# A new order of the instructions on every engine of an eight-core graph-attention kernel

**Trace summary.** The page is one execution under the profiler, slowest core; times in us unless marked ns, Lnnn a source line. Parts: engine busy times, 40 slices in busy tenths (PEclk is TensorE's granted clock), DMA queues, the critical chain, the costliest instruction groups (busy, mean ns, idle before and its releaser), DMA issues.

```text
span 138.6 us, 2540 instructions; the slowest of 8 cores (137.3 to 138.6 us)
## 1 busy us (share of the span) xinstructions
PE 128.5 (93%) x810; PEld 101.1 (73%) x810; DVE 90.8 (65%) x245; ACT 87.9 (63%) x220; POOL 82.7 (60%) x116
## 2 busy tenths in 40 slices
PE   4989989999999999999999999999999977994891
PEld 1344674433868988989999989999999656883660
DVE  2208445995763765698355794876848977659773
ACT  7264169988899997499634887448837547331320
POOL 2300346999407647674956788899888894354600
PEclk9999996899999999999999999999999999999998
DMA  3899998000000000000000000000000020001004
GB/s 78 137 317 304 328 287 320 15 0 0 5 0 5 0 0 0 2 0 0 5 0 0 7 0 0 0 0 7 0 0 0 0 80 0 0 0 76 0 2 151
DMA packets 3004, 7.37 MB, mean 53 GB/s; under 512 B 432, under 2 KB 816, under 8 KB 2864
## 3 DMA queue, kind: packets, MB, share of 16 engines
q1 hardware_dynamic: 2992, 7.22, 17.2%
HBM read 6.17 MB, written 1.05 MB: 52 GB/s over the span
## 4 chain that ended last, share of the span: by engine, by line
PE 68%; POOL 9%; DMA 8%; SPq 4%; DVE 3%; ACT 3%; issue 3%; ACTq 0%; POOLq 0%
PE ps L1175 62%; DMA xa<-in_all 8%; PE ps L1312 3%; SPq L385 1%; PE ps L1395 1%; POOL lend L493 1%; POOL h_lo L458 1%; POOL wo L514 1%; POOL late L481 1%; POOL late L486 1%; PE ps L1270 1%; POOL lend L514 1%; SPq L367 1%; ACT h L987 1%; PE ps L1436 1%
## 5 line engine op out<-in xcount | busy, mean ns | idle before, releaser
L458 POOL TENSOR_TENSOR h_lo<-lend,h_hi 128x512 fp32r<-128x512 f32 x12 | 15.5, 1301 | 5.2 <-ACT h_hi L1006 5.2
L1175 PE MATMUL ps<-lend,ht_full 128*128 128x512 f32 x32 | 16.1, 642 | 0.0
L1175 PE MATMUL ps<-wo_hi,h_hi 128*128 128x256 f32 x48 | 14.1, 294 | 0.0
L951 ACT ACTIVATE lend<-ps 128x512 f32<-128x512 f32 x16 | 9.4, 598 | 7.2 <-PE ps L1175 7.0
L502 POOL TENSOR_TENSOR lend<-lend,zr 128x512 f32<-128x512 f32 x8 | 8.2, 1039 | 8.7 <-DVE zr L697 8.7
L1175 PE MATMUL ps<-wo_hi,h_lo 128*128 128x256 f32 x48 | 13.4, 279 | 0.0
L1175 PE MATMUL ps<-wo_lo,h_hi 128*128 128x256 f32 x48 | 13.4, 278 | 0.0
L974 ACT ACTIVATE lend<-lend,zm 128x128 f32<-128x128 f32 x32 | 12.4, 392 | 0.8 <-DVE zm L692 0.5
L465 POOL TENSOR_SCALAR lend<-lend 128x512 f32<-128x512 f32 x16 | 9.9, 625 | 4.0 <-ACT lend L951 3.7
L1175 PEld LDWEIGHTS ps<-lend,ht_full 128*128 128x128 f32 x32 | 6.2, 207 | 7.5 <-issue 6.8
L686 DVE SCALAR_TENSOR_TENSOR lend<-lend,ps 128x512 f32<-128x512 f32 x12 | 8.1, 683 | 5.0 <-POOL lend L465 5.0
(11 more groups left out here) (193 smaller groups left out, 396.6 us busy)
## 6 DMA issues: line engine op xcount, KB each, us to landing
lend<-in_all SPq DMA_DIRECT2D x4, 512.0 KB, 8.5
xa<-in_all SPq DMA_DIRECT2D x4, 256.0 KB, 10.6
wo<-in_all SPq DMA_DIRECT2D x1, 1024.0 KB, 13.3
rows_bc<-in_all SPq DMA_DIRECT2D x1, 768.0 KB, 14.7
out<-res SPq DMA_DIRECT2D x3, 256.0 KB, 2.1
l1w_sb<-in_all SPq DMA_DIRECT2D x1, 512.0 KB, 15.4
ffn_sb<-in_all SPq DMA_DIRECT2D x1, 512.0 KB, 15.9
out<-res SPq DMA_DIRECT2D x2, 128.0 KB, 1.7
```

The lines of the kernel that those rows point to most:

```text
L458: pool.tensor_tensor(h2_lo[:, u, :, :].rearrange("p c n -> p (c n)"), h2v[u % 2][:, :], h2_hi[:, u, :, :].rearrange("p c n -> p (c n)").bi ...
L951: act.activation(h2e[u % 2][:, :], ps[:, H2_BANK[p.k][u], :], ACT.Exp).then_inc(S["heads_exp"], 1)
L1175: return pe.matmul(out_, lhs, rhs, start=start, stop=stop)
```

**Starting point.**

| | value |
|---|---|
| two timed runs | 140.89 and 158.16 us (median 149.52) |
| profiled execution: time, span of the slowest core | 140.7 us, 138.6 us |
| spans of the eight cores | 137.3 to 138.6 us |
| TensorE busy | 128.5 us, 93% of the span, 810 matmuls |
| VectorE, ScalarE, GpSimd busy | 90.8, 87.9, 82.7 us |
| chain that ended last | TensorE 68%, GpSimd 9%, DMA 8% of the span |

**Reference program.**

```python
def gat_heads(x, adj, W, a):                 # W: [H, F, O], a: [H, 2 O]
    Wh = einsum('bnf,hfo->bhno', x, W)
    f1 = einsum('bhno,ho->bhn', Wh, a[:, :O]); f2 = einsum('bhno,ho->bhn', Wh, a[:, O:])
    e = leaky(f1[..., :, None] + f2[..., None, :], 0.01)
    attn = softmax(where(adj > 0, e, -1e9), axis=-1)
    return einsum('bhnm,bhmo->bhno', attn, Wh)

h = relu(layernorm(x))
g = elu(gat_heads(h, adj, W_heads, a_heads))          # 4 heads, 256 -> 4 x 256
o = elu(gat_heads(concat_heads(g), adj, W_out, a_out))  # 1 head, 1024 -> 256
y = relu(o @ w1 + b1) @ w2 + b2 + o
x = x + layernorm(y) * gamma + beta
h = relu(layernorm(x))
x = x + deg * (h @ Wi.T + b) + adj @ (h @ Wj.T)
```

**Change tried.** The same steps stand in another order in the lists of GpSimd, VectorE, ScalarE and TensorE; the list of loads and stores is as before. Splits of weights (`out_low`, `ffn_low`, `heads_low(1)`, `out_high(3)`) stand later, between steps of the pairs. `h2_early` of pair 0 goes by graph. The PSUM bank tables are new, and with them every `bank_free`. The 30 warming matmuls are distributed anew. Cut to the beginnings of the lists, two tables, and the end of TensorE's list:

```diff
-GH_BANK = ((1, 2, 3, 5,), (1, 5, 4, 0,), (4, 2, 3, 6,), (4, 6, 0, 5,))
+GH_BANK = ((1, 2, 3, 5,), (2, 7, 0, 7,), (2, 5, 7, 0,), (4, 3, 7, 6,))
-H2_BANK = ((4, 3, 6, 0,), (1, 3, 7, 5,), (7, 0, 5, 1,), (1, 0, 2, 6,))
+H2_BANK = ((4, 1, 5, 3,), (2, 0, 3, 1,), (5, 6, 7, 5,), (3, 0, 5, 4,))
...
@@ gpsimd
-            rstd1(pair(0)); rstd1(pair(1)); rstd1(pair(2)); out_low(0); out_low(1); out_low(2); out_low(3); h_low(pair(2)); ffn_low(0); ffn_low(1)
-            rstd1(pair(3)); soft(pair(0), 0); soft(pair(0), 1); h_low(pair(3)); soft(pair(1), 0); soft(pair(1), 1); soft(pair(2), 0)
+            rstd1(pair(0)); rstd1(pair(1)); rstd1(pair(2)); rstd1(pair(3)); soft(pair(0), 0); soft(pair(0), 1); h_low(pair(2)); soft(pair(1), 0)
+            elu_less(pair(0), 0); out_low(0); elu_less(pair(0), 1); soft(pair(1), 1); out_low(1); elu_less(pair(0), 2); soft(pair(2), 0)
+            soft(pair(2), 1); elu_less(pair(0), 3); elu_less(pair(1), 0); out_low(2); ffn_low(0); h_low(pair(3)); soft(pair(3), 0)
+            elu_less(pair(1), 1); h2_low(pair(1), 0); elu_less(pair(1), 2); h2_low(pair(1), 1); out_low(3); ffn_low(1); elu_less(pair(1), 3)
...
@@ vector
-            selectors(); norm1_stats(pair(0)); norm1_var(pair(0)); heads_low(0); heads_low(1); wv_odd(pair(0), 1); norm1_stats(pair(1)); adj_rows()
-            norm1_var(pair(1)); adj_cast(); norm1_stats(pair(2)); degree(); mask_cast(); norm1_var(pair(2)); wv_odd(pair(0), 3); wa_copy()
-            deg_weights(); f_rows_split(pair(0)); l1w_low(); soft_max(pair(0), 0); norm1_stats(pair(3)); soft_max(pair(0), 1); norm1_var(pair(3))
+            norm1_stats(pair(0)); norm1_var(pair(0)); wv_odd(pair(0), 1); selectors(); norm1_stats(pair(1)); adj_cast(); norm1_var(pair(1))
+            norm1_stats(pair(2)); mask_cast(); norm1_var(pair(2)); wa_copy(); adj_rows(); f_rows_split(pair(0)); f_rows_split(pair(1)); degree()
+            norm1_stats(pair(3)); soft_max(pair(0), 0); norm1_var(pair(3)); soft_max(pair(0), 1); heads_low(0); soft_sum(pair(0), 0)
...
@@ scalar
-            row_selectors(); norm1(pair(0)); ht_copy(pair(0)); heads_high(0); heads_high(1); wv_even(pair(0), 0); wv_even(pair(0), 2); norm1(pair(1))
-            norm1(pair(2)); ht_copy(pair(1)); out_high(0); out_high(1); out_high(2); out_high(3); l1w_high(); h_high(pair(2)); ffn_high()
+            norm1(pair(0)); ht_copy(pair(0)); wv_even(pair(0), 0); heads_high(0); heads_high(1); row_selectors(); norm1(pair(1)); norm1(pair(2))
+            ht_copy(pair(1)); wv_even(pair(0), 2); out_high(0); out_high(1); out_high(2); h_high(pair(2)); ht_copy(pair(2)); l1w_high()
...
@@ tensor
-            warm(16, 0); h_transposes(pair(0)); warm(4, 1); wv_unit(pair(0), 0); wv_unit(pair(0), 1); wv_unit(pair(0), 2); heads_products(0)
-            wv_unit(pair(0), 3); heads_products(1); heads_products(2); h_transposes(pair(1)); heads_products(3); h_transposes(pair(2))
-            score_rows(pair(0), bank_free=(("ht_copied", 0, 1),)); wv_unit(pair(1), 0, bank_free=(("wv_even", 0, 1),))
+            warm(15, 0); h_transposes(pair(0)); warm(4, 1); wv_unit(pair(0), 0); wv_unit(pair(0), 1); wv_unit(pair(0), 2); heads_products(0)
+            heads_products(1); wv_unit(pair(0), 3); heads_products(2); heads_products(3); warm(1, 6); h_transposes(pair(1)); score_rows(pair(0))
+            score_rows(pair(1), bank_free=(("ht_copied", 0, 1),)); h_transposes(pair(2), bank_free=(("wv_even", 0, 1),))
...
-            mixed_low(pair(3), 0); mixed_high(pair(3), 1, bank_free=(("result_ready", 1, 1),)); gather(pair(2), bank_free=(("h3t_lo", 2, 1),))
-            mixed_low(pair(3), 1); gather_half(pair(3), 0, bank_free=(("normal2_scaled", 3, 1),))
-            gather_half(pair(3), 1, bank_free=(("h3t_lo", 3, "first"),))
+            mixed_high(pair(3), 1, bank_free=(("h3t_lo", 2, 1),)); gather(pair(2), bank_free=(("normal2_scaled", 3, 1),)); mixed_low(pair(3), 1)
+            gather_half(pair(3), 0, bank_free=(("result_ready", 1, 1),)); warm(1, 0, bank_free=(("h3t_lo", 3, "first"),)); gather_half(pair(3), 1)
+            warm(3, 3, bank_free=(("mj_lo", 2, 1), ("mi_added", 2, 1),))
```

More of the change, by code:

```diff
@@ L536, in _ @@
[L536 to L539, removed]
@@ new lines, in _ @@
+            elu_less(pair(2), 2); ov_low(pair(0)); add_beta(pair(0)); h2_low(pair(2), 0); h2_low(pair(2), 1); elu_less(pair(2), 3)
+            hidden_low(pair(0)); h2_low(pair(2), 2); h2_low(pair(2), 3); rstd2(pair(0)); out_less(pair(1)); scale2(pair(0)); elu_less(pair(3), 0)
+            ov_low(pair(1)); add_beta(pair(1)); h2_low(pair(3), 0); elu_less(pair(3), 1); elu_less(pair(3), 2); rstd3(pair(0)); hidden_low(pair(1))
+            h2_low(pair(3), 1); elu_less(pair(3), 3); h2_low(pair(3), 2); add_bias(pair(0)); h2_low(pair(3), 3); out_less(pair(2)); rstd2(pair(1))
@@ L545, in _ @@
+            ov_low(pair(2)); scale2(pair(1)); add_beta(pair(2)); hidden_low(pair(2)); rstd3(pair(1)); add_beta(pair(3)); rstd2(pair(2))
+            add_bias(pair(1)); scale2(pair(2)); rstd3(pair(2)); rstd2(pair(3)); rstd3(pair(3)); add_bias(pair(2)); add_bias(pair(3))
         @block.vector
@@ L878, in _ @@
[L878 to L893, removed]
@@ new lines, in _ @@
+            soft_max(pair(2), 1); elu(pair(0), 2); soft_sum(pair(2), 0); soft_sum(pair(2), 1); soft_max(pair(3), 0); wv_odd(pair(1), 3)
+            elu(pair(0), 3); heads_low(1); soft_sum(pair(3), 0); soft_max(pair(3), 1); elu(pair(1), 0); deg_weights(); at_low(pair(2), 0)
+            wh2_scores(pair(0)); at_low(pair(2), 1); elu(pair(1), 1); rows2_copy(pair(0)); gh_low(pair(2), 0); elu(pair(1), 2); gh_low(pair(2), 1)
+            gh_low(pair(2), 2); gh_low(pair(2), 3); soft_max2(pair(0)); at_low(pair(3), 0); soft_sum2(pair(0)); soft_sum(pair(3), 1); soft2(pair(0))
@@ new lines, in _ @@
+            hidden_whole(pair(1)); elu(pair(3), 2); soft_max2(pair(2)); soft_sum2(pair(2)); soft2(pair(2)); add_b2(pair(1)); elu(pair(3), 3)
+            norm2_stats(pair(1)); norm2_var(pair(1)); out_elu(pair(2)); h3t_low(pair(0)); wh2_scores(pair(3)); residual2(pair(1)); rows2_copy(pair(3))
+            add_mi(pair(0), 0); hidden_whole(pair(2)); soft_max2(pair(3), 0); norm3_stats(pair(1)); soft_max2(pair(3), 1); soft_sum2(pair(3), 0)
+            norm3_var(pair(1)); soft2(pair(3), 0); mj_low(pair(0), 0); add_mi(pair(0), 1); soft_sum2(pair(3), 1); mj_low(pair(0), 1)
@@ new lines, in _ @@
+            soft2(pair(3), 1); add_b2(pair(2)); norm2_stats(pair(2)); norm2_var(pair(2)); result(pair(0)); h3t_low(pair(1)); out_less_here(pair(3), 0)
+            out_elu(pair(3), 0); out_less_here(pair(3), 1); out_elu(pair(3), 1); residual2(pair(2)); norm3_stats(pair(2)); norm3_var(pair(2))
+            add_mi(pair(1), 0); hidden_last(pair(3)); add_mi(pair(1), 1); mj_low(pair(1), 0); mj_low(pair(1), 1); norm2_stats_last(pair(3))
+            norm2_var(pair(3)); h3t_low(pair(2)); scale2_first(pair(3), 0); scale2_first(pair(3), 1); residual2_last(pair(3), 0)
@@ L898, in _ @@
+            residual2_last(pair(3), 1); norm3_stats(pair(3), 0); norm3_stats(pair(3), 1); norm3_var(pair(3)); center3_here(pair(3), 0)
+            center3_here(pair(3), 1); result(pair(1)); deg_rstd_here(pair(3)); h3t_low(pair(3), 0); mj_low(pair(2), 0); add_mi(pair(2), 0)
+            mj_low(pair(2), 1); h3t_low(pair(3), 1); add_mi(pair(2), 1); add_mi_last(pair(3), 0); result(pair(2)); result(pair(3), 0)
             add_mi_last(pair(3), 1); result(pair(3), 1)
@@ L1112, in _ @@
[L1112 to L1115, removed]
@@ new lines, in _ @@
+            wv_even(pair(1), 2); at_high(pair(1), 0); elu_exp(pair(0), 2); score_leaky(pair(2), 1); soft_exp(pair(2), 0); at_high(pair(1), 1)
+            soft_exp(pair(2), 1); score_leaky(pair(3), 0); elu_exp(pair(0), 3); score_leaky(pair(3), 1); elu_exp(pair(1), 0); soft_exp(pair(3), 0)
+            at_high(pair(2), 0); wh2_copy(pair(0), 0); elu_exp(pair(1), 1); wh2_copy(pair(0), 1); h2_high(pair(1), 0); at_high(pair(2), 1)
+            soft_exp(pair(3), 1); gh_high(pair(2), 0); gh_high(pair(2), 1); elu_exp(pair(1), 2); h2_high(pair(1), 1); out_high(3); gh_high(pair(2), 2)
@@ new lines, in _ @@
+            gh_high(pair(2), 3); elu_exp(pair(1), 3); score_leaky2(pair(0)); h2_high(pair(1), 2); at_high(pair(3), 0); soft_exp2(pair(0))
+            h2_high(pair(1), 3); elu_exp(pair(2), 0); a2_copy(pair(0)); elu_exp(pair(2), 1); at_high(pair(3), 1); out_exp(pair(0))
+            wh2_copy(pair(1), 0); elu_exp(pair(2), 2); ov_high(pair(0)); h2_high(pair(2), 0); wh2_copy(pair(1), 1); h2_high(pair(2), 1)
+            elu_exp(pair(2), 3); hidden_relu(pair(0)); score_leaky2(pair(1)); h2_high(pair(2), 2); gh_high(pair(3), 0); soft_exp2(pair(1))
@@ new lines, in _ @@
+            gh_high(pair(3), 1); h2_high(pair(2), 3); gh_high(pair(3), 2); a2_copy(pair(1)); gh_high(pair(3), 3); out_exp(pair(1)); norm2(pair(0))
+            ov_high(pair(1)); elu_exp(pair(3), 0); wh2_copy(pair(2), 0); wh2_copy(pair(2), 1); h2_high(pair(3), 0); elu_exp(pair(3), 1)
```

(65 more changed lines are left out.)

126 lines of the change are left out of this document (32 added, 94 removed).

**Estimate beforehand.** The prediction took TensorE to bound the kernel in its long middle, 30 to 110 us, leaving gains only at the ends: 140.7 - 1.0 (start) - 0.8 (end) = 138.9, said as 139.0 us, range 136.4 to 142.2 us.

**After the run.** Change in run time: -2.6%.

The changed kernel takes 137.54 us, the median of 11 runs (136.86 to 138.44). The kernel before, timed beside it, takes 141.78 us (10 runs, 140.33 to 158.76). The ratio is 0.974 with a 95% interval of 0.970 to 0.978: faster. Runs in which the cores of one die ran at a lower clock are left out of every ratio, so two of the experiments have none; the span of cores 4 to 7 (the median of the four, in runs in which each of them had a mean clock of at least 0.975) is therefore given as well, 137.7 to 139.2 us for the kernel before in the runs beside the experiments and 134.3 to 135.0 us for the changed one.

A forecast was written before the change was run, and what follows sets the result against it.

The forecast's parts named there:

- Within 2%: Whole kernel: the case that its time changes by less than 2% either way, chance 0.58; faster by over 2% had 0.31.
- The end, 0.8 us: After 110 us: the last pair's chain stays, only its filling is new, with some ten warming matmuls; 0.8 us gained.
- The idle time of 7.1 us after 110 us: TensorE idle at the end, 1.71 + 1.76 + 3.67 us, taken as the last pair's chain through norms, GpSimd and store.
- The start, 1.0 us: From 20 to 30 us: of 2.4 us lost to clock and idle time, less than half is won, 1.0 us.
- the clock (0.58 and 1.10 us): From 20 to 30 us, clock 0.83: extra time of four score-row matmuls (0.58 us) and four weight products (1.10 us).
- idle time (0.76 us): TensorE idle from 20 to 30 us, counted as 0.76 us of the 2.4 us to be won there.
- The middle, nothing: From 30 to 110 us TensorE is always busy with unchanged work, so no order gains there, unless short stalls hide.
- The rival, three waits of 1.3 us for moved splits of weights: Saturated middle: second graph pair's products wait for moved splits, nothing won at the ends; 144.6 us, over 2% slower, chance 0.11.

**Why the change is faster, and where the prediction missed.**

**The main cause is the order of the in-order lists at the end.** From the last pair's score sums of the second layer to the last result ("the end") the kernel took 30.7 us before and 28.4 to 28.5 us after, on every core. The kernel before with nothing but the end of its lists in the new order took 28.8 to 28.9 us for it; the changed kernel with the old end took 30.3 to 30.5. Every engine works through one list in order, so a step that only fills time delays a step behind it that is ready. On the slowest core before, six matmuls of the second residual layer (107.59 to 109.07 us) stood on TensorE ahead of the last pair's scores, whose input VectorE had done at 108.11. In the change they stand behind, and the scores start 2.5 us sooner; 1.3 of these were had when the end began. Later a gather of 0.81 us stood ahead of the last pair's feed-forward product; in the change it runs inside a wait behind that product, which starts 3.1 us sooner. The last result ends 3.6 us sooner. On GpSimd a 1.27 us addition of pair 3 cost about 0.5 us: the split of pair 2's hidden layer behind it had its input at 109.94 us and started at 110.42. Seven warming matmuls cost nothing, as TensorE waited for that split until 111.77 us in any case. What each of these moves is worth was read from the trace; only the end as a whole was tried. The Trainium skill, page "PSUM — Partial Sum Buffer", section "Engine vs sequencer instructions", says that the queues of ScalarE, VectorE and GpSimd are strict FIFO and that matmuls start and complete in program order. The traces agree: the addition held back the split, and the filling product the scores, though both had their inputs.

**The second part is the start, 1.2% of the time.** Three holds lay on the same work. The clock fell on seven of eight cores (granted 0.83 from 20 to 30 us on the slowest), so that the score rows came late. VectorE's list stood at a step waiting for a load of constant rows until 21.1 to 22.4 us, with the split of the score rows behind it. GpSimd computed splits until 31.5 us on the slowest core, ahead of the norm of pair 3. This is that GpSimd list on the slowest core of the kernel before; the last row is the norm's first step:

```profile
29.03 2.49 POOL L476 TENSOR_TENSOR w_lo<-ffn_sb,w_hi 128x512 fp32r<-128x512 f32 x2
31.61 0.19 POOL L432 TENSOR_SCALAR a_ve<-a_mv 128x2 f32<-128x2 f32 x1
```

With TensorE's start alone in the new order, the clock was 1.00 from 20 to 30 us on all cores, yet on cores 4 to 7 the transposes of pair 3 and all that followed came no sooner. With the wait for the constant rows moved alone, the split of the score rows started no earlier on a core whose clock fell; on two cores whose clock stayed up two holds were gone, and the end still began no sooner (105.18 and 105.75 us, 104.35 to 105.73 before). With all three taken away the kernel took 0.988 of the time before (0.978 to 0.997). The span of cores 4 to 7 (the median of the four) fell by 0.7 us, from 138.0 to 137.3 in the middle of the runs; the rest of the 1.2% is that the slowest core stood nearer to the others (0.4 to 0.8 us above the median, 0.5 to 2.4 before). The new start and the new end together, with the middle as before, took 0.977, beside 0.974 for the whole change.

Point by point:

- **The total.** 139.0 us was forecast as 140.7 - 1.0 - 0.8, in a range of 136.4 to 142.2; 137.54 was measured, inside it. "Within 2%" was given the largest chance, 0.58, and 2.6% came. The profiled time fell by 3.2 us, where 1.8 were counted.
- **The end, 0.8 us: this step failed.** It held that the last pair's chain through norms, GpSimd and store stays as it is and that only its filling is new. The steps of the chain did stay. But the chain was as long as what stood ahead of it in each list, and that changed: 2.2 to 2.3 us, of which the order at the end alone gave 1.9. The idle time of 7.1 us after 110 us was taken for the chain's own, yet a part of it was the echo of filling placed too early: one wait of 1.76 us for a split on VectorE shrank to 0.82 when the gather ahead of the chain moved into it.
- **The start, 1.0 us: near in size by luck, wrong in mechanism.** All that lies ahead of the end brought 1.3 us in the trace (it begins at 104.41 instead of 105.73 us); the start alone brought 0.5 us in a trace and 0.7 us in the spans of cores 4 to 7. The term was made up from the clock (0.58 and 1.10 us) and idle time (0.76 us), counted at less than half because row copies wait for x. The clock alone, with the other two holds in place, gave nothing on the cores where it was back. The idle time of 0.76 us was no sign of the hold either: the waits that mattered stood on VectorE and GpSimd, where TensorE's busy time does not show them while it works on something else.
- **The middle, nothing: open.** TensorE is busy from 30 to about 105 us in both kernels but for 0.5 us in the change, as the prediction read it. Still, 0.7 to 0.8 us between the change and the kernel with only start and end reordered is assigned by no run; a wait of 0.47 to 1.49 us at the first softmax transposes, which the change does not have, has its size.
- **The rival, three waits of 1.3 us for moved splits of weights: did not come.** No wait on TensorE in the change is for a split of weights. This is all it waits for on the slowest core after its first matmul (us in total, times, longest):

```profile
PE ps L1175 <- DVE late L843: 0.8, 1, 0.8
PE ps L1175 <- POOL late L486: 0.7, 2, 0.4
PE ps L1175 <- DVE g_parts L669: 0.5, 1, 0.5
```

Left open: how the 1.2% of the start divides among its three holds, since each hides the others, and what the new order and banks of the middle are worth.

**What to carry to other kernels.**

Where every engine works through a fixed list, idle time at the end is not the price of the chain until one has looked at what stands in the list ahead of each of its steps; put filling behind a step of the chain that comes ready soon, even at the cost of a short wait (0.50 us here, ahead of scores that started 2.5 us sooner). A hold that is found at the start may hide another of nearly the same length on another engine: ask which releaser comes next before its length is counted as gain, and take the holds away together when single ones show nothing.

**What the runs showed of the hardware.**

**VectorE beside GpSimd.** One VectorE instruction, `deg_weights` on 128x256 float32, took from 0.45 to 1.44 us on the eight cores of one execution of the kernel before. Core 0 and core 2, VectorE:

```profile
21.27 1.44 DVE L592 TENSOR_SCALAR deg_bias<-rows_bc,deg 128x256 f32<-128x256 f32 x1 [1.62 <-DMA rows_bc<-in_all]
```

```profile
21.08 0.45 DVE L592 TENSOR_SCALAR deg_bias<-rows_bc,deg 128x256 f32<-128x256 f32 x1 [1.20 <-DMA rows_bc<-in_all]
```

GpSimd on core 0, with the splits of the output weights:

```profile
20.06 5.00 POOL L417 TENSOR_TENSOR wo_lo<-wo,wo_hi 128x512 fp32r<-128x512 f32 x4 [2.84 <-ACT wo_hi L917]
```

The four splits of core 0 are 1.25 us apart, so two of them end at about 21.31 and 22.56; the VectorE instruction began 0.04 us ahead of the first of these and ended at 22.71, 0.15 us after the second. On core 2 a split ended at about 21.37, and the VectorE instruction at 21.53, 0.16 us later. On all eight cores it ended 0.13 to 0.16 us after the end of a split: it came through where one split ended and the next had not begun. The Trainium skill, page "SBUF — State Buffer", section "Who interferes with whom", tells of such an exclusion: a VectorE operation in a mode that uses two ports and a GpSimd operation share a pair of ports, and the one that comes second is blocked until the other is done. The eight cores agree with it, and the price here was up to one split, 1.0 us.

**The clock.** A fall of the granted clock to a mean of 0.83 over 10 us on the slowest core looked like the largest loss of the start, 1.7 us by the durations of the products. It cost nothing that could be seen beside the other holds: in the kernel before, the core that kept 1.00 began the end at 104.4 us and those with the fall at 104.3 to 105.7. Where it outlasted them it cost time: with only the end reordered, the clock fell twice as long on two cores (mean 0.72 from 18 to 30 us, 0.86 on the others) and late on a third (0.58 from 26 to 30 us, where four weight products took 3.26 us against 1.94 at a clock of 1.00), and these began the end at 106.1 to 107.2 us, the other five at 104.7 to 105.3.
